# A new order for the opening stage of a two-block gated Toeplitz kernel

## The edit

- x (all four groups) and the L0 half of the weights `wuv` are issued by ScalarE instead of SyncE, ahead of ScalarE's first table load; the L2 half of `wuv` is a transfer of its own, later in SyncE's queue.
- On TensorE the v products of each group stand between the steps of the position network; the u products of group 0 precede the second `pick`; the u products of group 1 to 3 stand between and behind the Toeplitz parts. Of 34 padding transposes in this stage 18 stay.
- On VectorE the mean square of group 3 and the first `to_lines_w` come behind the network's last step, ahead of the coefficients; the lines along H of group 0 come ahead of the lines along W of groups 1 to 3.
- The first split moves from VectorE to GpSimd, so that GpSimd makes both first splits in turn.
- The first axis's `matrices` move from VectorE to ScalarE, and all matrix copies write `bd` in rows that are contiguous and read PSUM with a stride.
- Banks are assigned anew to fit the order.

```diff
@@ -263,12 +263,12 @@
         def uv_bank(l, r, m):
-            return CH * (r - 2) + m - CH if l == 0 and m >= CH and r >= 2 else MM + uv_index(r, m) % 4
+            return (0, 2, MM)[r - 1] + m - CH if l == 0 and m >= CH and r else MM + uv_index(r, m) % 4
         def toep_bank(l, axis, k):
-            return (k + 4) % 8 if axis else (k % 4 if l else MM + k % 4)
+            return (k + 4) % 8 if axis else (k % 4 if l else MM + (k + 2) % 4)
         def fft_bank(r, h):
@@ -308,8 +308,8 @@
         def blocks(l, axis, half):
-            return (ps[0:E, pick_bank(l, axis) + half, :].rearrange("p (j c s) -> p j c s", c=CH, s=SB),
-                    bd[:, l, axis, :, :].rearrange("p s (c h j) -> p h j c s", c=CH, h=2)[:, half, :, :, :])
+            return (ps[0:E, pick_bank(l, axis) + half, :].rearrange("p (j c s) -> p s c j", c=CH, s=SB),
+                    bd[:, l, axis, :, :].rearrange("p s (c h j) -> p h s c j", c=CH, h=2)[:, half, :, :, :])
         def round_of(k):
@@ -330,19 +330,16 @@
         def _(sp):
             sp.dma_start(mrows_sb[:, 0:M_LB], mrows[:, 0:M_LB]).then_inc(mrows_in, 16)
             sp.dma_start(const_sb[:, :], consts).then_inc(const_in, 16)
-            sp.dma_start(resid(0), x[:, tiles(0), :]).then_inc(x_in[0], 16)
             sp.dma_start(lw_sb[:, :, 0, :], lw[:, :, 0, :]).then_inc(lw_in[0], 16)
             sp.dma_start(mrows_sb[:, M_LB:N_MROWS], mrows[:, M_LB:N_MROWS]).then_inc(lb_in, 16)
             for i in range(1, RL):
                 sp.dma_start(lw_sb[:, :, i, :], lw[:, :, i, :]).then_inc(lw_in[i], 16)
-                sp.dma_start(resid(i), x[:, tiles(i), :]).then_inc(x_in[i], 16)
-            sp.dma_start(wuv_sb[:, :, :], wuv).then_inc(wuv_in, 16)
-            sp.dma_start(resid(RL), x[:, tiles(RL), :]).then_inc(x_in[RL], 16)
             sp.dma_start(ow_sb[:, :, :], ow).then_inc(ow_in, 16)
             sp.dma_start(rows_sb[0:PARTS * SB, 0:R_BO], rows[0:R_BO].partition_broadcast(PARTS * SB)).then_inc(ob_in, 16)
             sp.dma_start(sel_sb[:, :, :, :], sel).then_inc(sel_in, 16)
             sp.dma_start(rows_sb[:, R_BO:N_ROWS], rows[R_BO:N_ROWS].partition_broadcast(P)).then_inc(rows_in, 16)
             sp.dma_start(wo_sb[:, :, :, :], wo).then_inc(wo_in, 16)
+            sp.dma_start(wuv_sb[:, 1, :], wuv[:, 1, :]).then_inc(wuv_in[1], 16)
             sp.dma_start(fwd_sb[:, :, :, :], fwd).then_inc(fwd_in, 16)
             sp.dma_start(w4_sb, w4).then_inc(w4_in, 16)
             sp.dma_start(inv_sb[:, :, :], inv).then_inc(inv_in, 16)
@@ -401,6 +398,8 @@
                 rpe_power(i)
                 power(P_GTU0, i)
+            split_parts(nc.gpsimd, pool, 0)
+            split_parts(nc.gpsimd, pool, 1)
             pool.wait_ge(const_in, 16)
             for h in range(2):
                 blocks = const_sb[:, K_SEL:K_SEL + NH]
@@ -408,7 +407,6 @@
...
-            split_parts(nc.gpsimd, pool, 1)
@@ -472,6 +470,11 @@
                 act.wait_ge(consts_set, 1)
                 nc.scalar.activation(warm[:, :], half_neg[:, 0:1], function).then_inc(warmed, 1)
+            act.dma_start(resid(0), x[:, tiles(0), :]).then_inc(x_in[0], 16)
+            act.dma_start(resid(1), x[:, tiles(1), :]).then_inc(x_in[1], 16)
+            act.dma_start(wuv_sb[:, 0, :], wuv[:, 0, :]).then_inc(wuv_in[0], 16)
+            for r in range(2, GROUPS):
+                act.dma_start(resid(r), x[:, tiles(r), :]).then_inc(x_in[r], 16)
             load_table(ACT.Silu)
             def squares(ph, r):
@@ -562,29 +565,31 @@
                                          bias=shift[:, 0:1], scale=1.0 / TEMP).then_inc(ex_ready, 1)
-            act.wait_ge(const_in, 16)
             squares(P_GTU0, 0)
             squares(P_GTU0, 1)
             scale(P_GTU0, 0)
             squares(P_GTU0, 2)
+            to_channels(P_GTU0, 0)
             scale(P_GTU0, 1)
-            to_channels(P_GTU0, 0)
             squares(P_GTU0, 3)
+            act.wait_ge(const_in, 16)
+            silus(0, 0, "v")
+            to_channels(P_GTU0, 1)
             scale(P_GTU0, 2)
-            to_channels(P_GTU0, 1)
+            to_channels(P_GTU0, 2)
+            silus(0, 1, "v")
             scale(P_GTU0, 3)
-            silus(0, 0, "v")
-            to_channels(P_GTU0, 2)
             to_channels(P_GTU0, 3)
-            for r in range(1, GROUPS):
-                silus(0, r, "v")
+            silus(0, 2, "v")
+            matrices(0, 0)
+            silus(0, 3, "v")
             silus(0, 0, "u")
-            silus(0, 1, "u")
             matrices(0, 1)
             lines(0, 0, 8)
+            silus(0, 1, "u")
             silus(0, 2, "u")
+            lines(0, 8)
             silus(0, 3, "u")
-            lines(0, 8)
             act.wait_ge(tables_set, 4)
             for axis in range(2):
@@ -694,7 +699,7 @@
...
                     i = uv_index(r, m)
-                    if i >= 4 and uv_bank(l, r, m) >= MM:
+                    if i >= 4 and (l == 1 or i < CH * (GROUPS + 1)):
                         r0, m0 = uv_product(i - 4)
@@ -715,10 +720,7 @@
             def matrices_made(l, axis):
-                if l == 0 and axis == 0:
-                    pe.wait_ge(bd_dve, 2)
-                else:
-                    pe.wait_ge(bd_act, 2 * (2 * l + axis))
+                pe.wait_ge(bd_act, 2 * (2 * l + axis + 1))
             def toeplitz(l, axis, first=0, last=8):
@@ -842,45 +844,41 @@
             rpe_layer(1)
             transposes(P_GTU0, 0)
             rpe_transpose(2)
-            spin(6)
+            spin(2)
             pe.wait_ge(lw_in[2], 16)
             rpe_layer(2)
+            pe.wait_ge(wuv_in[0], 16)
+            gates(0, 0, 0, CH)
             transposes(P_GTU0, 1)
-            pe.wait_ge(wuv_in, 16)
-            gates(0, 0, 0, 1)
             rpe_transpose(3)
-            gates(0, 0, 1, CH)
+            spin(2, 7)
             rpe_coefs()
+            gates(0, 1, 0, CH)
             transposes(P_GTU0, 2)
             transposes(P_GTU0, 3)
-            gates(0, 1, 0, CH)
+            gates(0, 2, 0, CH)
             pe.wait_ge(sel_in, 16)
             pe.wait_ge(xnT_ready, GROUPS)
+            pe.wait_ge(parts_ready[0], 1)
+            pick(0, 0)
+            gates(0, 3, 0, CH)
+            gates(0, 0, CH)
             pe.wait_ge(coef_ready, 2)
-            pe.wait_ge(parts_ready[0], 1)
-
-            pick(0, 0)
-            gates(0, 2, 0, CH)
-            gates(0, 3, 0, CH)
             pe.wait_ge(parts_ready[1], 1)
             pick(0, 1)
-            pe.wait_ge(v_ready, v_count(0, 2, 0))
-            spin(8, uv_bank(0, 0, CH))
-            gates(0, 0, CH)
-            pe.wait_ge(v_ready, v_count(0, 3, 0))
-            spin(6, uv_bank(0, 1, CH))
+            pe.wait_ge(v_ready, CH * GROUPS)
+            toeplitz(0, 0, 0, 2)
+            pe.wait_ge(u_ready, u_group(0, 0))
+            toeplitz(0, 0, 2, 8)
             gates(0, 1, CH)
-            pe.wait_ge(u_ready, u_group(0, 0))
-            toeplitz(0, 0, 0, 2)
-            pe.wait_ge(u_ready, u_group(0, 1))
-            toeplitz(0, 0, 2, 8)
+            matrices_made(0, 1)
             gates(0, 2, CH)
-            matrices_made(0, 1)
+            toeplitz(0, 1, 0, 4)
+            pe.wait_ge(u_ready, u_group(0, 2))
+            toeplitz(0, 1, 4, 8)
+            pe.wait_ge(conv_ready, 8 + CH)
             gates(0, 3, CH)
-            toeplitz(0, 1, 0, 4)
-            pe.wait_ge(u_ready, u_group(0, GROUPS - 1))
-            toeplitz(0, 1, 4, 8)
             pe.wait_ge(wo_in, 16)
             project(0, 0, 0)
             project(0, 1, 0)
@@ -888,6 +886,7 @@
...
             pe.wait_ge(parts_ready[2], 1)
+            pe.wait_ge(u_ready, u_group(0, GROUPS - 1))
@@ -951,6 +950,7 @@
...
             transposes(P_GTU1, 1)
+            pe.wait_ge(wuv_in[1], 16)
             for r in range(GROUPS):
@@ -1082,13 +1082,6 @@
                     nc.vector.transpose(xh[:, :, b * N:(b + 1) * N].rearrange("p s n -> p n s"),
                                         v_ch[:, b, :, :, :].rearrange("p i c j -> p j c i")).then_inc(xh_ready, 1)
-            def matrices(l, axis):
-
-                dve.wait_ge(pick_done, 2 * l + axis + 1)
-                for half in range(2):
-                    src, dst = blocks(l, axis, half)
-                    nc.vector.tensor_copy(dst, src).then_inc(bd_dve, 1)
-
             def from_w(l, r):
                 dve.wait_ge(conv_ready, 16 * l + 8)
@@ -1172,20 +1165,18 @@
                 rpe_norm(i)
                 if i < RL:
                     rpe_features(i)
-                mean_square(P_GTU0, i)
-                if i < RL:
+                    mean_square(P_GTU0, i)
                     rpe_next(i)
             rpe_last()
             rpe_repeat()
+            mean_square(P_GTU0, GROUPS - 1)
+            to_lines_w(0, 0)
             coefs(0)
-            split_parts(nc.vector, dve, 0)
             coefs(1)
-            to_lines_w(0, 0)
-            matrices(0, 0)
-            to_lines_w(0, 1)
-            to_lines_w(0, 2)
```

(47 more changed lines are left out.)

## What the kernel has to compute

```python
xn = srms(x)                                   # x / root of its mean square over channels
u = jax.nn.silu(xn @ Wu + bu)                  # 96 -> 192
v = jax.nn.silu(xn @ Wv + bv)
a_h = tno_coeffs(H, r2_pw, r2_pb, r2_lw, ...)  # position network: 3 layers of 128 x 128 over positions
a_w = tno_coeffs(W, r1_pw, r1_pb, r1_lw, ...)
out = tno_apply(v, a_h, -3) + tno_apply(v, a_w, -2)   # Toeplitz product along H and along W
out = u * out
return out @ Wo + bo + x

def rpe_forward(pos, pw, pb, lw, lb, ow, ob):  # in tno_coeffs, for each position
    x = jax.nn.relu(pos @ pw + pb)
    for i in range(lw.shape[0]):
        x = jax.nn.relu(srms(x)) @ lw[i] + lb[i]
    return jax.nn.relu(srms(x)) @ ow + ob
```

## Where the time went without the edit

| what | value |
|---|---|
| time, median of 3 runs | 210.75 us (208.6 to 212.09) |
| time of the profiled execution | 208.2 us |
| its span in the trace | 206.4 us |
| TensorE matmul busy | 188.7 us (91%) |
| VectorE busy | 149.3 us (72%) |
| ScalarE busy | 109.7 us (53%) |
| GpSimd busy | 76.0 us (37%) |
| one v activation, ScalarE L504, mean | 679 ns |
| one v transpose along W, VectorE L1076, mean | 1936 ns |
| the two matrix copies of the first axis, VectorE L1090 | 1.94 us |
| first-axis split on VectorE, L288 to L298, from and to | 16.73 to 19.36 us |
| second-axis split on GpSimd, L288 to L298, from and to | 16.77 to 19.65 us |

### Profiler output for the unedited kernel

The page is one execution under the profiler, slowest core; times in us unless marked ns, Lnnn a source line. Parts: engine busy times, 40 slices in busy tenths (PEclk is TensorE's granted clock), DMA queues, the critical chain, the costliest instruction groups (busy, mean ns, idle before and its releaser), DMA issues.

```text
span 206.4 us, 5179 instructions
## 1 busy us (share of the span) xinstructions
PE 188.7 (91%) x2187; PEld 155.4 (75%) x2187; DVE 149.3 (72%) x303; ACT 109.7 (53%) x205; POOL 76.0 (37%) x86
## 2 busy tenths in 40 slices
PE   7588999999994978998979999979899899999994
PEld 6345559599994878997944778623499799999993
DVE  2568999796999999247487524989947999525344
ACT  3388549763615899337447347357197600407631
POOL 1478577170937950000134413440003567111100
PEclk9999999999999799999999999999999955559999
DMA  5999900000000000000000000000000000000022
GB/s 143 264 279 423 342 25 5 5 3 3 3 3 0 5 0 0 3 0 0 3 2 0 0 3 0 0 0 0 3 5 3 0 3 0 2 0 0 3 75 77
DMA packets 6235, 8.70 MB, mean 42 GB/s; under 512 B 2460, under 2 KB 5596, under 8 KB 6084
## 3 DMA queue, kind: packets, MB, share of 16 engines
q1 hardware_dynamic: 6212, 8.37, 12.9%
HBM read 7.58 MB, written 0.79 MB: 41 GB/s over the span
## 4 chain that ended last, share of the span: by engine, by line
PE 51%; DVE 27%; ACT 9%; issue 4%; POOL 3%; DMA 3%; SPq 2%; DVEq 0%; ACTq 0%
PE ps L759 9%; PE ps L738 8%; PE ps L786 6%; PE ps L703 6%; PE ps L817 4%; ACT gtu_arena L537 4%; DVE gtu_arena L1076 4%; DVE gtu_arena L1110 3%; PE ps L827 3%; PE ps L655 3%; PE ps L797 3%; DVE gtu_arena L1097 3%; DMA xt<-in_x 3%; PE ps L806 3%; PE ps L774 2%
## 5 line engine op out<-in xcount | busy, mean ns | idle before, releaser
L370 POOL TENSOR_TENSOR rstd<-var,half_neg 128x4 f32<-128x4 f32 x20 | 20.4, 1018 | 61.5 <-DVE var L1014 31.0
L759 PE MATMUL ps<-wo_sb,gtu_arena 96*128 96x96 f32 x224 | 34.6, 329 | 1.0 <-DVE gtu_arena L1103 1.0
L759 PEld LDWEIGHTS ps<-wo_sb,gtu_arena 96*128 96x128 f32 x224 | 33.8, 243 | 1.6 <-DVE gtu_arena L1103 1.1
L738 PEld LDWEIGHTS ps<-gtu_arena,bd 32*32 32x32 f32 x768 | 27.8, 105 | 2.9 <-issue 2.2
L703 PE MATMUL ps<-xnT,wuv_sb 96*96 96x512 f32 x64 | 29.6, 598 | 0.1
L738 PE MATMUL ps<-gtu_arena,bd 32*32 32x128 f32 x768 | 28.5, 268 | 0.6 <-DVE gtu_arena L1076 0.6
L521 ACT ACTIVATE gtu_arena<-ps 96x512 f32<-96x512 f32 x32 | 18.3, 599 | 10.1 <-PE ps L738 10.0
L485 ACT ACTIVATE sq<-xt 128x384 f32<-128x384 f32 x12 | 6.2, 518 | 28.5 <-DVE xt L1140 22.1
L392 POOL TENSOR_TENSOR gtu_arena<-gtu_arena,gate 96x1024 f32<-96x1024 f32 x4 | 9.5, 2366 | 28.8 <-DVE gtu_arena L1097 23.3
L703 PEld LDWEIGHTS ps<-xnT,wuv_sb 96*96 96x96 f32 x64 | 9.8, 164 | 12.6 <-issue 11.5
L1097 DVE STREAM_TRANSPOSE gtu_arena<-gtu_arena 96x1024 f32<-96x1024 f32 x8 | 15.0, 1938 | 5.5 <-ACT gtu_arena L521 5.5
(11 more groups left out here) (100 smaller groups left out, 323.1 us busy)
## 6 DMA issues: line engine op xcount, KB each, us to landing
spec_arena<-in_w SPq DMA_DIRECT2D x1, 3456.0 KB, 16.9
xt<-in_x SPq DMA_DIRECT2D x4, 192.0 KB, 4.9
xs<-in_lw SPq DMA_DIRECT2D x3, 256.0 KB, 4.2
out<-xs SPq DMA_DIRECT2D x3, 192.0 KB, 1.9
ow_sb<-in_ow SPq DMA_DIRECT2D x1, 384.0 KB, 7.1
wuv_sb<-in_wuv SPq DMA_DIRECT2D x1, 288.0 KB, 5.9
rows_sb<-in_rows SPq DMA_DIRECT2D x1, 288.0 KB, 7.5
mw_sb<-in_mw SPq DMA_DIRECT2D x2, 144.0 KB, 15.7
```

Source lines behind the costliest of these rows:

```text
L370: nc.gpsimd.tensor_tensor(rstd[:, ph, tiles(r)], var[:, ph, tiles(r)], half_neg[:, :], ALU.pow).then_inc(rstd_ready, 1)
L738: mm = nc.tensor.matmul(ps[quadrant(g), toep_bank(l, axis, k), P * (s % 4):P * (s % 4 + 1)], bd[quadrant(g), l, axis, s, :], src[quadrant( ...
L759: mm = nc.tensor.matmul(ps[:, r, t * E:(t + 1) * E], src[:, c, (GT * r + t) * P:(GT * r + t + 1) * P], wo_sb[:, l, c, :], start=((axis == ...
```

## Measured

Run time went down by 1.1%.

| what | before | changed |
|---|---|---|
| time, median of 20 executions | 209.44 us (206.29 to 213.64) | 207.65 us (203.92 to 215.31) |
| ratio to the kernel before, 95% interval | | 0.9891 [0.9844, 0.9939] |
| traced execution: its time, its span | 208.2, 206.4 us | 211.69, 209.9 us |
| changed kernel traced a second time: time, span, ratio beside that trace | | 208.37, 206.6 us, 0.9868 [0.9812, 0.9924] |
| first Toeplitz stretch starts, second ends (traces) | 30.80, 48.66 us | 34.63, 52.53 us (second trace) |

The change makes the kernel about 1.1% faster by the ratio, 2.3 us of 209.44; the medians of all executions differ by 1.8 us. The granted clock of TensorE differs from one execution to the next, and the ratios compare only the undisturbed executions, those near the fastest of their kernel, to which the first traced execution of the changed kernel does not belong.

What follows compares the result with a forecast made beforehand. TensorE, nearly gapless but ordered in the opening by what feeds it, was taken as the bound; 4.7 us from earlier Toeplitz stretches plus perhaps half from contiguous copy writes gave 210.75 - 5.1 = 205.6 us, 8 in 10 between 202.0 and 209.5.

Steps and rivals of the forecast that it cites:

- Coefficients near 16.2, splits until 19.2: Opening, ahead of the first Toeplitz stretch: coefficients ready near 16.2 us, their splits, the first now on GpSimd, done at 19.2.
- Matrix copies 2.0 us: Opening, behind splits and selection (1.0 us): the matrix copies, moved to ScalarE, add 2.0 us ahead of the first Toeplitz stretch.
- the first Toeplitz stretch then starts near 26.0: End of the summed chain in the opening: the first Toeplitz stretch starts near 26.0 us instead of 30.8.
- VectorE's transposes back follow that end: Behind the second Toeplitz stretch, ending about 43.9 instead of 48.66 us: VectorE follows, so 4.7 us reach the kernel's end.
- The way to slower that was named: Idle time ahead of the Toeplitz products: the clock falls without padding, first stretch 14 us instead of 7, 213 us; slower 0.11.
- The gain from x on ScalarE's queue: Start of the opening: x from a second queue ends the late squaring at 8.48 us that makes the position network wait.

## Review

### Why the prediction was right in direction and twice too large

The forecast was 205.6 us, a gain of 5.1 us on the 210.75 us then measured, with 202.0 to 209.5 us as the range and a chance of 0.57 for a gain of over 2%. The median was 207.65 us, a ratio of 0.9891 [0.9844, 0.9939], which is 2.3 us of the 209.44 us that the kernel before took in the same comparison; a change within 2% had been given 0.32. Part of the nearness in time is luck: in that comparison the kernel before itself came out 1.3 us below the 210.75 us from which the forecast was taken.

The main cause of the measured gain, as far as the runs show it, is that TensorE, which sets the end of the opening, has less to do ahead of the end of the second Toeplitz stretch. Between the start of the first stretch and the end of the second nothing changed (17.9 us before and after); what moved is when the first can start and how much of the u products it carries with it. With the u products alone put back in their old places (and the banks and the Silu order that go with them) the second stretch ended at 54.34 us against 52.53 us in a trace of the changed kernel with the same clock, and the first residual add came at 66.45 against 64.66 us: 1.8 us. In both of these traces the granted clock had fallen ahead of the first stretch. In a trace of the changed kernel with padding transposes added in TensorE's gaps, where it held, TensorE waited 0.29 us for VectorE ahead of that stretch, so up to 0.3 us of the 1.8 would be hidden there, an estimate.

The stages behind the opening give nothing in the traces: from the first residual add to the end of the span there were 145.6 us before and 145.3 us in a trace of the changed kernel with ScalarE's scaling of x group 3 moved ahead of the copy of group 2's transposes, each with a late stretch of some 20 us at half clock. In the two traced executions of the changed kernel a fall of the granted clock in the opening took the gain back and more, and the opening ended 3.9 us later than in the trace of before; the mean clock of the 20 executions went from 0.896 to 0.983, so the median probably holds executions with and without such a fall. That the median gains by the 1.8 us is therefore inferred and not shown, and the rest of the gain was not isolated part by part. Putting x and its weights back on SyncE's queue gave 0.9961 [0.9852, 1.007], which holds both no loss and the whole gain.

Point by point:

- "Coefficients near 16.2, splits until 19.2": in another run with that scaling moved forward, in which the granted clock held at 1.00, the coefficients came at 16.7 to 17.7 us and the first split ended at 20.1 us, so the path through GpSimd was about 0.9 us late. In the second trace of the changed kernel the split ended at 21.67 us, and it was not what TensorE waited for there either.
- "Matrix copies 2.0 us": they took 1.08 us for two in the new layout, and ran beside the v products, off the chain that released the first stretch; here the forecast was too cautious.
- **The step that failed** is "the first Toeplitz stretch then starts near 26.0" (its terms add up to 25.5). The sum followed the coefficients and put the in-order queues of ScalarE and TensorE at nothing. On ScalarE the scaling of x group 3 stands behind the copy of group 2's transposes and the v activations of group 1. Its input was ready at 17.66 us, it ran at 21.32 us, and TensorE stood idle for 2.89 us ahead of the last x transposes, with the v products and the selection queued behind them; the first stretch started at 34.63 us. With that one scaling moved forward it started at 27.17 and 28.26 us in two traces, still 1.2 to 2.3 us behind the forecast. In the later of the two the chain ran through the last v products, 1.90 us on TensorE behind the first selection, a term that the sum does not have. The second Toeplitz stretch then ended at 46.2 us in both traces, against 48.7 us before and 43.9 us in the forecast, and the kernel took 0.982 [0.975, 0.989] of the time before, some 0.5% less than the changed kernel beside it, though the intervals overlap.
- "VectorE's transposes back follow that end" held: from the end of the second stretch to the first residual add there were 12.1 us before and after.
- The way to slower that was named, a granted clock that falls in idle time, did come, in both traced executions and in another place: after the wait of 2.89 us TensorE ran at 0.50 from 22 to 32 us, and four passes of v products took 3.41 instead of 1.72 us. With padding transposes in the gaps the clock stayed at 1.00, and the way from the last x transposes to the first Toeplitz product shrank from 12.1 to 8.1 us. That is what such an execution loses when the clock falls: 4.0 us. In the ratio it did not show, since the padded kernel took 0.9918 [0.9859, 0.9976] of the time before, no less than the changed one; but its padding also delayed the first network layer from 7.33 to 8.47 us, so how much of the missing gain the clock explains stays open.
- The gain from x on ScalarE's queue was taken whole, without its cost. x groups 0 and 1 were squared by 5.9 us, where group 1 had waited until 8.48 us, but the first network layer, which waits for its weights, started at 7.33 us instead of 6.23. With x and its weights back on SyncE's queue that layer started at 5.81 us. The Trainium skill, "DMA: Bandwidth & Descriptors", section "Issuing engines are not separate DMA queues", says that transfers started by different engines run on the same 16 DMA engines and interleave. By that rule x takes its share from the weights, and these starts agree.

What stays open: no trace shows the changed kernel with the clock at 1.00 through the opening. That such executions exist is inferred from five that had a mean clock of 0.983 and took 205.19 to 205.44 us, beside five of the kernel before at the same mean clock with 205.55 to 208.61 us. How the 2.3 us divide between the u products, the padding that went (14 transposes, 1.7 us in the trace of before, between the first selection and the first stretch), and the wait that came was not measured in executions with the same clock.

### What to carry to other kernels

Where one engine is busy to the end of a stage, count what stands in its queue ahead of the stage's last product, and move what is not needed there behind it; 1.8 us came from one pair of products in one pair of traces. When work is put between the steps of another chain, walk each in-order queue once more for an instruction whose input is long ready and that stands behind one that waits; here one scaling on ScalarE held TensorE for 2.9 us. Don't judge a change of 1% by one trace of each kernel: at the same span, 206.4 and 206.6 us, the openings differed by 3.9 us.

### What the runs showed of the hardware

- Writing the matrix copies in contiguous runs and reading PSUM with a stride, instead of the other way round, took ScalarE's 96x512 copy in float32 from a mean of 1139 ns in the trace of before to 589 ns in the second trace of the changed kernel, as long as its plain copies of that size (about 595 ns).
- In both traces of the changed kernel the granted clock fell to 0.50 after a wait of 2.9 us on TensorE and stayed there some 10 us, with TensorE busy throughout. With 20 padding transposes in that gap, which left a wait of 0.71 us, it stayed at 1.00, and so it did with waits of 0.9 us in the same stage (25.48 and 29.11 us, in a trace of the kernel with x group 3 scaled earlier). In the second trace of the changed kernel it also fell behind waits of 0.7 and 1.5 us around 7 us, for some 3 us (0.58 and 0.56 in the stretches from 8 to 12 us).
- Late in each of the eight traces there is a stretch at half clock although TensorE is busy nearly all the time in it, 7 to 27 us long: some 20 us in the trace of before, where it began near 165.6 us, behind a wait of 0.97 us, and some 10 us in the second trace of the changed kernel. From the first residual add to the end of the span the first of these two took 145.6 us and the second 141.9 us, a difference larger than what the change is worth. As a wait of 0.97 us came ahead of a fall here and waits of 0.9 us came ahead of none in the opening, these rows do not show what length of wait is safe.
